# A graph network's V projection read by input tiles, its edge search moved behind it with one product for 128 output rows, and ten products on a constant tile at the start

### What does this kernel compute?

```
def layer0(x, edge_index, edge_type, w...):
    q = x @ wq.T + bq ; k = x @ wk.T + bk ; v = x @ wv.T + bv
    q2, k2, v2 = q @ wiq.T + biq, k @ wik.T + bik, v @ wiv.T + biv      # 16 heads of 64
    mask = full((N, N), -inf).at[src, dst].set(softplus(edge_type_weights)[edge_type - 1])
    diag = where(isneginf(diagonal(mask)), softplus(...)[3], diagonal(mask))
    attn = softmax(q2 @ k2^T / 8 + mask)
    return (attn @ v2) @ wo.T + bo
def layer1(x, edge_index, ...):                                          # 4 heads of 64
    x = rmsnorm(x) @ W_down
    src, dst = concat(edge_index, loops)
    e = att . leaky_relu((x @ Wl)[src] + (x @ Wr)[dst])
    alpha = softmax of e over the edges of one dst
    return segment_sum(alpha * (x @ Wl)[src], dst) @ W_up
x = layernorm(x + layer0(x)) ; x = layernorm(x + layer1(x))
# E = 6528 edges = 51 tiles of 128 = 17 groups of 3 tiles
```

### What does the change do?

- V's weight chunks are cut by input tile, as V2's are. All eight banks accumulate one output tile each, chunk by chunk, and are evacuated together after V's last chunk. xT comes in five pieces (1, 1, 2, 2, 2 tiles), with W chunks 1 and 2 between them; the small loads come after.
- The edge search starts behind the first V2 chunk and runs on to the first K2 chunk (17 groups, as before). The ends of the edges come once more as rows (34 x 384 integers), and a group's keys are spread by one fp32r product of 128x384: a constant column picks the two rows of the group and forms N * src + dst. 
- The groups are searched in an order that goes round the three mask tables, and the three tables' indirect DMAs run side by side from the start, without the lag of six.
- Before the first product TensorE multiplies a constant 128x512 tile of ones ten times.

```diff
@@ -40,13 +40,15 @@
-MASK_TILES = ET // MASK_TABS
-MASK_LAG = 6
+MASK_GROUPS = -(-EG // MASK_TABS)
+MASK_TILES = [GT * min(MASK_GROUPS, EG - MASK_GROUPS * i) for i in range(MASK_TABS)]
+GROUP_ORDER = [MASK_GROUPS * i + k for k in range(MASK_GROUPS) for i in range(MASK_TABS) if MASK_GROUPS * i + k < EG]
...
 SLOPE = 0.2
+WARM_FIRST = 10
...
@@ -56,7 +58,8 @@
-XP = 4
+X_PIECES = [slice(0, 1), slice(1, 2), slice(2, 4), slice(4, 6), slice(6, 8)]
+X_PIECE = [0, 1, 2, 2, 3, 3, 4, 4]
...
@@ -66,6 +69,11 @@
+def evac_bank(g):
+    return g if g < V2_ else evac_number(g) % 2
...
@@ -160,6 +168,12 @@
+        end_row = at("end_row", 66 * K, [P, GT * P], I32)
+        end_row_r = at("end_row_r", 67 * K + 512, [P, GT * P], F32R)
+        end_unit = at("end_unit", 69 * K, [P, EG], F32)
+        end_unit_r = at("end_unit_r", 69 * K + 512, [P, EG], F32R)
+        first = at("first", 84 * K, [P, 512], F32)
+        first_r = at("first_r", 86 * K, [P, 512], F32R)
...
@@ -339,7 +359,11 @@
-            if V2_ <= g < K0:
+            if g == V2_ - 1:
+                eng.wait_ge(proj_done, FT)
+            elif g < V2_:
+                eng.wait_ge(v_step, g + 1)
+            elif V2_ <= g < K0:
...
@@ -357,17 +381,21 @@
-            for c in range(XP):
-                s = slice(2 * c, 2 * c + 2)
+            for c, s in enumerate(X_PIECES):
...
                     eng.dma_start(w_raw[:, 0, HALF[1]], w_stream[0][:, HALF[1]]).then_inc(w_loaded[0], 16)
-                    eng.dma_start(ints[:], edges).then_inc(small_loaded, 16)
-                    eng.dma_start(w4[:], etw.partition_broadcast(P)).then_inc(small_loaded, 16)
-                    eng.dma_start(colv[:], cols).then_inc(small_loaded, 16)
-            load_chunk(1)
-            for g in range(2, CHUNKS):
+                if c == 1:
+                    load_chunk(1)
+                if c == 2:
+                    load_chunk(2)
+            eng.dma_start(ints[:], edges).then_inc(small_loaded, 16)
+            eng.dma_start(w4[:], etw.partition_broadcast(P)).then_inc(small_loaded, 16)
+            eng.dma_start(colv[:], cols).then_inc(small_loaded, 16)
+            eng.wait_ge(end_clear, 1)
+            eng.dma_start(end_row[0:2 * EG, :], ends).then_inc(end_loaded, 16)
+            for g in range(RAW, CHUNKS):
...
@@ -437,6 +465,14 @@
+            eng.memset(end_row[:], 0).then_inc(end_clear, 1)
+            eng.memset(end_unit[:], 0.0).then_inc(end_step, 1)
+            eng.wait_ge(end_step, 1)
+            eng.affine_select(out=end_unit[:], in_=end_unit[:], compare_op=ALU.not_equal, fill=float(N),
+                              base=0, pattern=[[-1, EG]], channel_multiplier=1).then_inc(end_step, 1)
+            eng.wait_ge(end_step, 2)
+            eng.affine_select(out=end_unit[:], in_=end_unit[:], compare_op=ALU.not_equal, fill=1.0,
+                              base=-EG, pattern=[[-1, EG]], channel_multiplier=1).then_inc(end_step, 1)
...
@@ -454,19 +490,18 @@
-            for step in range(MASK_TILES + MASK_LAG * (MASK_TABS - 1)):
+            for k in range(MASK_TILES[0]):
                 for i in range(MASK_TABS):
-                    k = step - MASK_LAG * i
-                    if not 0 <= k < MASK_TILES:
+                    if k >= MASK_TILES[i]:
                         continue
-                    t = MASK_TILES * i + k
-                    eng.wait_ge(idx_ready, t // GT + 1)
+                    t = MASK_TILES[0] * i + k
+                    eng.wait_ge(idx_ready, GROUP_ORDER.index(t // GT) + 1)
...
             for i in range(MASK_TABS):
-                eng.wait_ge(mask_put[i], 16 * MASK_TILES)
+                eng.wait_ge(mask_put[i], 16 * MASK_TILES[i])
...
@@ -523,34 +558,46 @@
-                    t = GT * j + i
+                    t = GT * GROUP_ORDER[j] + i
...
-            for c in range(XP):
-                s = slice(2 * c, 2 * c + 2)
+            def x_hi(c):
+                s = X_PIECES[c]
                 eng.wait_ge(x_loaded[c], 16)
                 eng.activation(xT_hi[:, s, :], xT_raw[:, s, :], ACT.Copy).then_inc(xhi_ready, 1)
-                if c < 2:
-                    eng.wait_ge((half_loaded, w_loaded[0])[c], 16)
-                    eng.activation(w_hi[:, 0, HALF[c]], w_raw[:, 0, HALF[c]], ACT.Copy) \
-                       .then_inc((half_hi_ready, w_hi_ready)[c], 1)
+            x_hi(0)
+            for c in range(2):
+                eng.wait_ge((half_loaded, w_loaded[0])[c], 16)
+                eng.activation(w_hi[:, 0, HALF[c]], w_raw[:, 0, HALF[c]], ACT.Copy) \
+                   .then_inc((half_hi_ready, w_hi_ready)[c], 1)
             for g in range(1, AHEAD):
+                x_hi(g)
                 split(g)
-            eng.wait_ge(softplus_in, 1)
-            eng.activation(sp[:, 1, :], sp[:, 0, :], ACT.Exp, scale=-1.0).then_inc(act_step, 1)
-            eng.wait_ge(act_step, 1)
-            eng.activation(sp[:, 2, :], sp[:, 1, :], ACT.Ln, bias=1.0).then_inc(softplus_log, 1)
+            for g in range(V0, V2_):
+                if AHEAD + g < len(X_PIECES):
+                    x_hi(AHEAD + g)
+                if g < V2_ - AHEAD:
+                    split(g + AHEAD)
+                if g == V0 + 2:
+                    eng.wait_ge(softplus_in, 1)
+                    eng.activation(sp[:, 1, :], sp[:, 0, :], ACT.Exp, scale=-1.0).then_inc(act_step, 1)
+                    eng.wait_ge(act_step, 1)
+                    eng.activation(sp[:, 2, :], sp[:, 1, :], ACT.Ln, bias=1.0).then_inc(softplus_log, 1)
             eng.wait_ge(small_loaded, 48)
+            eng.wait_ge(end_loaded, 16)
+            eng.activation(end_row_r[:], end_row[:], ACT.Copy).then_inc(end_row_ready, 1)
+            split(V2_)
+            split(V2_ + 1)
             for g in range(V0, V2_):
-                split(g + AHEAD)
                 evac(g, a_hi[:, g - V0, :], colv[:, BV, g - V0:g - V0 + 1])
-                if g >= V0 + 2:
-                    count_same(g - V0 - 2)
+            split(V2_ + 2)
             for g in range(V2_, K0):
                 split(g + AHEAD)
-                count_same(g - V0 - 2)
+                if g > V2_:
+                    count_same(g - V2_ - 1)
...
@@ -559,12 +606,13 @@
-                if g - V0 - 2 < EG:
-                    count_same(g - V0 - 2)
+                count_same(g - V2_ - 1)
...
                 split(g + AHEAD)
+                if g - V2_ - 1 < EG:
+                    count_same(g - V2_ - 1)
...
@@ -748,7 +796,7 @@
-                s = slice(GT * j, GT * j + GT)
+                s = slice(GT * GROUP_ORDER[j], GT * GROUP_ORDER[j] + GT)
...
@@ -767,35 +815,15 @@
-            for c in range(XP):
-                s = slice(2 * c, 2 * c + 2)
+            link(eng.memset(first[:], 1.0))
+            eng.tensor_copy(first_r[:], first[:]).then_inc(first_ready, 1)
+            def x_lo(c):
+                s = X_PIECES[c]
...
                                   ALU.subtract).then_inc(xlo_ready, 1)
-                if c < 2:
-                    eng.wait_ge((half_hi_ready, w_hi_ready)[c], 1)
-                    eng.tensor_tensor(w_lo[:, 0, HALF[c]], w_raw[:, 0, HALF[c]], w_hi[:, 0, HALF[c]].bitcast(F32),
-                                      ALU.subtract).then_inc((half_lo_ready, w_lo_ready)[c], 1)
...
@@ -806,16 +834,52 @@
+            x_lo(0)
+            for c in range(2):
+                eng.wait_ge((half_hi_ready, w_hi_ready)[c], 1)
+                eng.tensor_tensor(w_lo[:, 0, HALF[c]], w_raw[:, 0, HALF[c]], w_hi[:, 0, HALF[c]].bitcast(F32),
+                                  ALU.subtract).then_inc((half_lo_ready, w_lo_ready)[c], 1)
+            for g in range(1, AHEAD):
+                x_lo(g)
+                split(g)
             for g in range(V0, V2_):
-                split(g + AHEAD)
-                if g >= V0 + 2:
-                    dedupe(g - V0 - 2)
+                if AHEAD + g < len(X_PIECES):
+                    x_lo(AHEAD + g)
+                if g < V2_ - AHEAD:
+                    split(g + AHEAD)
+                if g == V0 + 1:
+                    eng.wait_ge(small_loaded, 48)
+                    eng.tensor_copy(srcf[:], ints[:, 0, :])
+                    eng.tensor_copy(dstf[:], ints[:, 1, :])
+                    link(eng.tensor_copy(typf[:], ints[:, 2, :]))
+                    eng.scalar_tensor_tensor(out=key0[:], in0=srcf[:], scalar=float(N), in1=dstf[:], op0=ALU.mult,
+                                             op1=ALU.add)
+                    link(eng.scalar_tensor_tensor(out=key1[:], in0=dstf[:], scalar=float(N), in1=srcf[:], op0=ALU.mult,
+                                                  op1=ALU.add))
+                    eng.scalar_tensor_tensor(out=sp[:, 0, :], in0=w4[:], scalar=-1.0, in1=w4[:], op0=ALU.mult,
+                                             op1=ALU.max).then_inc(softplus_in, 1)
+                if g == V0 + 3:
+                    eng.wait_ge(consts, 3)
+                    eng.tensor_copy(ident_r[:], ident[:]).then_inc(ident_ready, 1)
```

(90 more changed lines are left out.)

### What did one profiled run look like?

The page is one execution under the profiler, slowest core; times in us unless marked ns, Lnnn a source line. Parts: engine busy times, 40 slices in busy tenths (PEclk is TensorE's granted clock), DMA queues, the critical chain, the costliest instruction groups (busy, mean ns, idle before and its releaser), DMA issues.

```text
span 495.2 us, 7723 instructions
## 1 busy us (share of the span) xinstructions
PE 449.8 (91%) x2718; PEld 422.5 (85%) x2718; DVE 352.3 (71%) x759; ACT 249.3 (50%) x566; POOL 215.9 (44%) x180
## 2 busy tenths in 40 slices
PE   3999999999999999999999999988799999618892
PEld 3999888999999999899999988868699999617881
DVE  4798778786444458888888884677677777738836
ACT  4654444454333334676676664406466666616421
POOL 7111125476442262687778772000047877830000
PEclk9999999999999999999999999999899999957897
DMA  8899964334343498333333334991000000036003
GB/s 269 305 262 213 411 233 127 106 115 128 125 127 128 127 293 233 49 38 45 43 44 45 43 44 140 287 415 62 0 3 1 2 2 1 1 112 270 1 0 129
DMA packets 26896, 61.64 MB, mean 124 GB/s; under 512 B 13168, under 2 KB 14576, under 8 KB 26352
## 3 DMA queue, kind: packets, MB, share of 16 engines
q1 hardware_dynamic: 14416, 54.78, 32.6%
q0 software_dynamic: 12448, 6.46, 9.8%
HBM read 51.81 MB, written 9.40 MB: 124 GB/s over the span
## 4 chain that ended last, share of the span: by engine, by line
PE 67%; POOL 11%; DVE 10%; DMA 4%; issue 4%; ACT 2%; SPq 1%; DVEq 0%; POOLq 0%; ACTq 0%
PE psum L1088 20%; PE psum L1090 20%; PE psum L1089 19%; POOL tab_score L500 11%; PE psum L1203 3%; PE psum L1124 2%; DMA w_raw<-in_w_stream 2%; DVE p L1019 2%; DMA sc<-tab_score 1%; DMA tab_score<-score_e,idx 1%; DVE sc L1014 1%; DVE w_lo L736 1%; PE psum L1300 1%; DVE at_lo L1027 1%; DVE stats L918 1%
## 5 line engine op out<-in xcount | busy, mean ns | idle before, releaser
L484 POOL DMA_INDIRECT tab_count<-same,idx x51 | 84.5, 1656 | 35.6 <-DMA tab_count<-same,idx 24.0
L466 POOL DMA_INDIRECT tab_mask<-wedge,idx x51 | 54.4, 1067 | 94.5 <-DMA tab_mask<-wedge,idx 73.2
L500 POOL DMA_INDIRECT tab_score<-score_e,idx x51 | 59.0, 1157 | 73.0 <-SPq L402 57.5
L736 DVE TENSOR_TENSOR w_lo<-w_raw,w_hi 128x1024 fp32r<-128x1024 f32 x55 | 67.7, 1232 | 21.3 <-ACT w_hi L512 21.1
L1088 PE MATMUL psum<-xT_hi,w_hi 128*128 128x384 f32 x192 | 66.7, 348 | 8.3 <-DVE w_lo L777 6.5
L1300 PE MATMUL psum<-lr_hi,onehot 128*128 128x260 f32 x306 | 73.4, 283 | 0.0
L1301 PE MATMUL psum<-lr_lo,onehot 128*128 128x260 f32 x306 | 73.3, 282 | 0.0
L1090 PE MATMUL psum<-xT_hi,w_lo 128*128 128x384 f32 x192 | 65.6, 342 | 0.0
L1089 PE MATMUL psum<-xT_lo,w_hi 128*128 128x384 f32 x192 | 65.6, 341 | 0.0
L512 ACT ACTIVATE w_hi<-w_raw 128x1024 fp32r<-128x1024 f32 x55 | 57.8, 1052 | 10.2 <-DMA w_raw<-in_w_stream 8.3
L1300 PEld LDWEIGHTS psum<-lr_hi,onehot 128*128 128x128 f32 x306 | 57.9, 189 | 0.0
(11 more groups left out here) (203 smaller groups left out, 1070.7 us busy)
## 6 DMA issues: line engine op xcount, KB each, us to landing
w_raw<-in_w_stream SPq DMA_DIRECT2D x60, 512.0 KB, 3.7
tab_score<-far SPq DMA_DIRECT2D x2, 2304.0 KB, 15.8
src_row<-in_srcL SPq DMA_DIRECT2D x1, 3264.0 KB, 13.5
dst_row<-in_dstL SPq DMA_DIRECT2D x1, 3264.0 KB, 19.9
sc<-tab_score SPq DMA_DIRECT2D x4, 768.0 KB, 9.2
xT_raw<-in_xT SPq DMA_DIRECT2D x4, 384.0 KB, 4.9
xn<-in_x SPq DMA_DIRECT2D x1, 1536.0 KB, 17.0
xn<-in_bo POOLq DMA_DIRECT2D x3, 512.0 KB, 14.3
```

Source lines behind the costliest of these rows:

```text
L466: eng.indirect_dma_start(tab_mask[i], bass.IndirectOffsetOnAxis(ap=idx0[:, t:t + 1].bitcast(U32), axis=0), wedge[:, t:t + 1], None).then_i ...
L484: eng.indirect_dma_start(tab_count[t % 2], bass.IndirectOffsetOnAxis(ap=idx1[:, t:t + 1].bitcast(U32), axis=0), same[:, t:t + 1], None, co ...
L500: eng.indirect_dma_start(tab_score[t % 2], bass.IndirectOffsetOnAxis(ap=idx1[:, t:t + 1].bitcast(U32), axis=0), score_e[:, NT + t, :], Non ...
L736: eng.tensor_tensor(w_slot(w_lo, wo_lo, down_lo, g), w_raw[:, g % RAW, :], w_slot(w_hi, wo_hi, down_hi, g).bitcast(F32), ALU.subtract).the ...
```

### How fast was the old version?

| what | value |
|---|---|
| time, median of 3 executions (range) | 499.26 us (495.97 to 503.16) |
| the profiled execution: its own time, its span | 496.99 us, 495.2 us |
| mean granted TensorE clock | 0.967 |
| TensorE busy of 0.00:24.00 | 15.70 us |
| TensorE busy of 24.00:32.00, of 96.00:110.00, of 110.00:130.00 | 8.00, 14.00, 20.00 us |
| start to start of V's 128x384 products, up to 14.74 us and after 15.43 us | 0.32 us, 0.173 us |
| chain of waits over the span: TensorE, GpSimd, VectorE, DMA | 67%, 11%, 10%, 4% |
| first and last start of the key products (L1124, 102 matmuls) | 19.6, 98.5 us |
| VectorE: w_lo of a chunk, v2_add, v2_lo, a_lo | 1.23, 0.68, 0.68, 0.61 us |
| VectorE busy of 96.00:110.00, of 130.00:150.00 | 12.33, 8.74 us |
| indirect DMAs to the mask tables, last starts | 160.06, 164.19, 168.55 us |
| last count read back after all count DMAs | 305.69 us |
| GpSimd busy in 330:350 and 440:495 | 0.00, 0.00 us |

### What happened to the run time?

Change in run time: +0.54%.

The changed kernel takes 501.98 us (median of 20 executions, 498.54 to 504.79), the kernel before 499.68 us in the same comparison (20 executions). The ratio is 1.0054, 95% interval 1.0028 to 1.0079: about half a per cent slower, where 488 us were forecast. The profiled execution took 501.69 us, its span is 499.9 us (495.2 before), and its mean granted TensorE clock is 0.953 (0.967 before). Some executions of one and the same kernel are slower than the rest at a lower clock; the ratios and their intervals use the fast ones alone, the medians use all.

The account below looks back on a forecast made before the run. The prediction took TensorE to bound the kernel where the change acts. Gains of 8.0 and 4.0 us less 2.0 made 10.0 us off 499.26, and about 1 us more for the profiled run gave 488.0 us, range 483.5 to 493.5.

Parts of the forecast that it names:

- What leaves TensorE's queue there shortens the run, and what follows moves up with it: From 24 to 150 us TensorE is busy nearly throughout, so work removed there shortens the run and later work starts sooner.
- The key products: Edge search on TensorE: a group's cost falls from 0.67 us to an allowed 0.2, over 17 groups 8.0 us off.
- The ramp: V's start: fewer x-load waits and earlier full pitch; V2 begins near 41.9 instead of 50.61 us, 4.0 us counted separately.
- VectorE's lag: K chunks: search beside splits and evacuation takes VectorE 5.3 us per 4.3 us TensorE period; 2.0 us charged against the gain.
- The mask comes sooner: Mask puts share three tables instead of one, so the mask should come sooner although the search ends later; no size given.
- The sum: Whole kernel: 8.0 + 4.0 - 2.0 = 10.0 us off 499.26, about 1 us more for the profiled run, giving 488.
- three terms: Cheaper key groups 8.0 us off, faster start of V 4.0 us off, VectorE falling behind in K 2.0 us against.
- The strongest way to the other side: VectorE stalls each K and K2 chunk and V starts late on its splits; 12 us given back, ending near 501.

### Why was the prediction wrong?

The main cause: the loads of V2's weights set when K could begin, and not TensorE. The fills of the score tables, 4.6 MB that layer 1 needs, stood in the load queue ahead of V2's chunks 12 and 13, and the DMA engines were busy without a break from 46 to 62 us at 362 to 437 GB/s. So V2's chunks 12, 13 and 14 landed at 56, 63 and 68 us whatever TensorE did, within 0.7 us of their times in the kernel before. Behind chunk 14 ScalarE and VectorE split, search and count in turn, 3.70 us a chunk, and this round reached K's start at 88.3 us, where TensorE in the kernel before had come by itself (88.9). The 9.4 us that V had gained turned into waits. With the two fills alone moved behind V2's chunks the changed kernel took 494.66 us instead of 501.98, its ratio to the kernel before 0.9907 (0.9867 to 0.9946) instead of 1.0054 (1.0028 to 1.0079), the V2 stage 40.4 us instead of 47.3, and K began at 82.0 us. The part of the loads is shown by this run. The part of the round is read from the traces: in the changed kernel, without its first ten products, and with the fills moved to either of two places, K begins 5.4 us after the round's last cast, wherever that falls between 76.6 and 83.6 us. No run changes the order of the round.

- *"What leaves TensorE's queue there shortens the run, and what follows moves up with it."* This is the step that failed. TensorE was busy all the time, but the work that feeds it was hardly ahead. The trace of the kernel before had shown it: ScalarE's splits of V2's chunks 12, 13 and 14 waited 0.4, 3.0 and 1.3 us for their loads, the DMA share was 1.00 from 48 to 64 us, and the search step that the key product at 73.68 us needs had ended only 1.5 us ahead of it. A wait on an engine off the path costs nothing until the path comes 9 us sooner. The prediction priced TensorE and VectorE's work in K, and put the load queue, and what VectorE and ScalarE hold back in V2, at nothing.
- *The key products, 8.0 us off.* The mechanism was right: a group costs 0.17 to 0.28 us of TensorE at full speed where it cost 0.67. In V2 and behind it these microseconds went into the waits.
- *The ramp: V2 to begin at 41.9 us, 8.7 us sooner.* It began at 41.0, 9.4 us sooner. But the ten constant products have little part in it: without them V2 began at 41.5 us and the time was 502.70 us (1.0062, 1.0020 to 1.0104), the same as with them. Seven key groups, which now stand behind V, are 4.7 us of it. The rest goes with V by input tiles, which no longer stands at the start for all of xT (1.0 us of idle time at 8.8 us before) and evacuates nothing within V (0.8 us of waiting for a_lo at 21.2 before); no run takes that order alone.
- *VectorE's lag, 2.0 us.* In late K and K2 TensorE waits 1.8 us in three waits of about 0.6 for a_lo, the low part of an evacuated tile, as forecast. It was mis-sized in one place: TensorE stood another 2.2 us at K's start for v2_add, which empties V2's banks, and then ran 3.0 us at half speed, 1.5 us lost. With the marking of duplicates left out on VectorE and the fills left in place the profiled span fell by 4.3 us and the median by 6.3, to 495.70 us (0.9917, 0.9872 to 0.9963). With the same work left out and the fills moved as well it was 488.97 us (0.9732, 0.9597 to 0.9866). That this is near the forecast 488 is chance: that kernel leaves out work which the forecast one does, and the interval is 13 us wide.
- *Half speed behind the stalls.* The prediction had none. After the 6.0 us of idle time the granted clock read 0.50, TensorE's lower level of 1.2 GHz, and the next chunk took 5.4 us instead of 4.1. The Trainium skill, "TensorE: Matmul & The Clock Gate", section "HAM oscillation — how this bites in real kernels", describes waits for loads in a matmul kernel that let the clock fall, so that the products behind them start slow. The trace agrees, 1.3 us on that chunk.
- *The mask comes sooner.* Right: it was read back at 157 us instead of 172. That turned out to matter: in the kernel before, the same move of the fills made the mask late (182 us) and the kernel slower (503.66 us, 1.0111, 1.0019 to 1.0204), with 4.5 us of waiting at Q2's start.
- *The sum, 488 us.* Its three terms give 489.3; the last microsecond, taken off because the profiled execution took 496.99 us, follows from no row.
- *The strongest way to the other side* named VectorE's lag in K and K2 and a late start of V, and 501 us. The kernel did end near 501 us, but that is mostly luck: V began on time (6.52 us), the waits for a_lo in K and K2 were as small as forecast, and 8.8 of the 13.3 us lost behind V were lost in V2, where the loads came late. The view of waits would have put it all on VectorE's search: it gives 7.3 us to the search's last step, and they went to 0.6 us when the fills moved and the search stayed.

What stays open. In every kernel run here a search group stands behind the split of a chunk that TensorE needs only later; no run puts it ahead, so how much of the loss that order alone would give back with the fills in place is not known. And chunk 10 landed at 47.7 to 51.6 us in the changed kernel and in every variant of it, with the score fills moved too. It stands behind the count tables' fills and a mask table's, which the change moved from 19.8 to 30.6 us; no run moved those.

### What carries over to other kernels?

Before you count a gain on the engine that is busy all the time, look how far its inputs are ahead of it: list when each input is ready against when it is used, over the stage that moves up, and subtract; the smallest slack (here 1.5 us) bounds the gain. A load is due not when the busy engine needs it but when the engine that prepares it comes to it in its queue: chunk 12 landed at 56 us and TensorE took it up at 68, and yet it held TensorE from 54.7 to 60.9 us, because other work stood behind its split. A load queue in order is a schedule of its own, and bulk transfers that nobody needs soon belong behind the loads that the path will meet next. Where a wait names an engine, follow it one step further, to what that engine waited for.

### What did the runs show of the hardware?

DMA engines can be busy and move little: in the changed kernel the DMA share was 1.05 at 45 GB/s from 34 to 37 us, and in the kernel before it was 1.23 at 35 GB/s from 37 to 40 us and 0.64 at 36 GB/s from 40 to 43, each time after the issue of the count tables' fills (27.9 to 31.6 us, and 31.0 to 34.1 in the kernel before). No run isolates which transfer it is.

The Trainium skill, "DMA: Bandwidth & Descriptors", section "Issuing engines are not separate DMA queues", says that transfers of all issuing engines share the same 16 DMA engines. This trace agrees: the 576 KB write of the first mask table, issued by GpSimd at 30.56 us among SyncE's, took 16.8 us to land, where the same write took 4.2 us in the kernel before, issued at 19.78 us.

Full pitch came at different distances from the first product: in the kernel before, with products from 6.51 us and 1.0 us of idle time at 8.8, after 8.2 us (14.74); in the changed kernel without the ten constant products, from 5.84 us and without a pause, after 4.9 us (10.76). That the pause makes the difference is my reading. Nor does the length of a wait tell by itself whether the clock falls: behind 2.2 us at K's start the changed kernel ran 3.0 us at half speed (granted clock 0.57 from 88 to 92 us), and with the fills moved it waited 3.3 us at the same place and went on at full pitch (1.00 from 80 to 88 us).
